# Moving the row-of-maxima matmuls ahead of the first scores matmul in an attention kernel

## The chip, the cores and the metric

The kernel runs on one core of one Trainium2 chip. The metric is the device time of one execution in microseconds (us), smaller is better; the reported time is the median of several executions. The engines are TensorE (PE, with its weight loads listed apart as PEld), VectorE (DVE), ScalarE (ACT), GpSimd (POOL) and SyncE (SP), which issues the DMAs. They run side by side and meet only at semaphores.

## The reference

Two attention layers work on an image of 2 x 48 x 48 tokens with 384 channels, 12 heads of width 32. The first is a neighbourhood attention (7 x 7 window plus 16 registers), the second, which the change touches, is a full attention over all 2304 tokens of an image with a decomposed relative position bias. Each layer normalises its input in groups and adds its result to it.

```python
def _L1_conv_ref(x, qkv_w, qkv_b, proj_w, proj_b, rel_pos_h, rel_pos_w):
    B, H, W, C = x.shape                       # 2, 48, 48, 384
    qkv = jnp.einsum('bhwc,oc->bhwo', x, qkv_w) + qkv_b
    ...
    attn = jnp.einsum('bqd,bkd->bqk', q, k)
    rel_h = jnp.einsum('bhwc,hkc->bhwk', r_q, Rh)
    rel_w = jnp.einsum('bhwc,wkc->bhwk', r_q, Rw)
    attn = (attn.reshape(B * nh, H, W, H, W) + rel_h[:, :, :, :, None] + rel_w[:, :, :, None, :]).reshape(B * nh, N, N)
    attn = jax.nn.softmax(attn, axis=-1)
    out = jnp.einsum('bqk,bkd->bqd', attn, v)
    ...
    out = jnp.einsum('bhwc,oc->bhwo', out, proj_w) + proj_b
    return out
...
x = x + _L0_conv_ref(_gn(x), ...)
x = x + _L1_conv_ref(_gn(x), ...)
```

## The kernel before

The kernel runs its parts one after the other: the front of layer 0 (normalisation and projections), its attention, its output projection, the front of layer 1, the full attention (`attention_full`), and the last projection. `attention_full` fills the time from about 1240 us to 3000 us.

It goes through 24 stages, one for each head and image (`each_stage`, n = 2h + b). A stage has six units of 384 queries, and a unit nine steps (`PAIRS`), so that a stage has 54 (`STEPS`). A step k treats two tiles of 128 keys. On each engine the order of the work is the order in which it is written; a wait holds up all that is written behind it on the same engine.

What happens to a unit of 384 queries, engine by engine:

- Maxima, 12 steps ahead (`AHEAD`). TensorE computes scores for the maxima in two "max pieces" of 384 columns a step (`max_piece`, L1653), 18 to a unit, into two alternating banks of PSUM (`max_acc`). VectorE reads them bank by bank (`maxima`, L1870 for a plain reduction; in every third step ScalarE copies one piece, L1791, and VectorE reduces both together, L1863). Each read counts up the semaphore `bank_read`, for which later max pieces wait. With the last piece of a unit VectorE writes the negated maximum of each query (`neg_max`, L1877), counted by `neg_ready`.
- The row. At the step with k mod 9 = 7 (`ROW_STEP`) TensorE turns the negated maxima into a row by three matmuls of 128 columns against the identity (`row_of_max`, L1666). The row goes into a bank of `max_acc` that the first max piece of the next unit has used in the step before, so TensorE waits for `neg_ready` and for the read of that piece (`bank_read`). ScalarE copies the row into the operand `q_b` (`place_row`, L1776, counted by `row_copied`), ahead of the exponential of the same step. The fourth max piece of the next unit waits for `row_copied`, and so do the scores of the new unit, two steps later.
- Scores, exponentials, weighted sum. `scores_of` gives two matmuls of 384 columns for each tile (L1680, L1682); through `q_b` the bias and the negated maximum are included. The first tile of a step waits for `prob_ready`, the exponential of two steps before, which frees its banks. ScalarE takes the exponential of both tiles at once (L1805). VectorE (three steps of nine) or GpSimd (six of nine) computes the low part of the probabilities (L1849), and TensorE adds up the weighted values three steps later (`weighted`, L1707 and L1708, 12 small matmuls a step).

Within a step the order on TensorE is: scores of the first tile, the row (one step of nine), scores of the second tile, a max piece, the weighted sum of three steps ago, the second max piece. In every third step the first max piece stands ahead of the second tile's scores.

The diff touches this place:

Of the kernel before, what the change touches and what calls it, by code (L numbers as in the profile page):

```python
# [1435 lines left out]
def attention_full(nc, ctx, x, mixin, dram, sem):  # L1436
# [74 lines left out]
    def ahead(n, k):  # L1511


        m = k + AHEAD
        if m < STEPS:
            return n, m
        return None if is_last(n) else (n + 1, m - STEPS)
# [8 lines left out]
    def is_round(m):  # L1526

        return m % ROUNDS == ROUNDS - 1
# [5 lines left out]
    def row_of(n, k):  # L1534


        unit = k // PAIRS + 1
        if k % PAIRS != ROW_STEP or (is_last(n) and unit == NA):
            return None
        return (n, unit) if unit < NA else (n + 1, 0)  # L1540
# [9 lines left out]
    def is_first(n):  # L1550
        return isinstance(n, int) and n == 0

    def is_last(n):
        return isinstance(n, int) and n == STAGES - 1

    with nc.Block() as block:
# [79 lines left out]
        def _(pe):  # L1636
            def max_piece(n, b, m, part):

                u, j = m // PAIRS, m % PAIRS * STEP_PIECES + part
                g = n * NA + u  # L1640
                behind_row = not (isinstance(g, int) and g == 0)
                before = j - 2 if j >= 2 else j + UNIT_PIECES - 2
                if behind_row and j == 3:
                    pe.wait_ge(row_copied, g)
                elif behind_row and j == 2:
                    pe.wait_ge(bank_read, g * UNIT_PIECES + 2)
                elif before % 2 == 0 and is_round(before // 2):
                    if due(rounds(g - (j < 2), before // 2)):
                        pe.wait_ge(lead_ready, rounds(g - (j < 2), before // 2))
                elif due(g * UNIT_PIECES + j - 1):  # L1650
                    pe.wait_ge(bank_read, g * UNIT_PIECES + j - 1)
                tile, piece = u * QT + j // PIECES, j % PIECES
                nc.tensor.matmul(max_acc[:, piece_bank(g, u, j), 0:PIECE], q_m[:, b, tile * 128:(tile + 1) * 128],  # L1653
                                 k_m[:, b, piece * PIECE:(piece + 1) * PIECE],
                                 start=True, stop=True).then_inc(bank_filled, 1)

            def row_of_max(n, u):

                g = n * NA + u
                pe.wait_ge(neg_ready, g + 1)  # L1660
                if isinstance(g, int) and g == UNITS - 1:
                    pe.wait_ge(bank_read, g * UNIT_PIECES + UNIT_PIECES - 1)
                else:
                    pe.wait_ge(bank_read, (g + 1) * UNIT_PIECES + 1)
                for t in range(QT):
                    last = nc.tensor.matmul(max_acc[:, u % 2, t * 128:(t + 1) * 128], neg_max[:, t, :], ident[:, :],  # L1666
                                            start=True, stop=True)
                last.then_inc(row_ready, 1)

            def scores_of(n, b, p, j):  # L1670

                a, k = p // PAIRS, p % PAIRS
                if j == 0:
                    if k == 0:
                        pe.wait_ge(row_copied, n * NA + a + 1)
                    if due(n * STEPS + p - 1):
                        pe.wait_ge(prob_ready, n * STEPS + p - 1)
                tile = 2 * k + j
                bank = scores[:, 2 * (p % 2) + j, 0:UNIT]
                nc.tensor.matmul(bank, k_a[:, b, tile * 128:(tile + 1) * 128],  # L1680
                                 q_a[:, b, tile // NA, a * UNIT:(a + 1) * UNIT], start=True, stop=False)
                last = nc.tensor.matmul(bank, k_b[:, tile % NA], q_b[:, b, a * UNIT:(a + 1) * UNIT],  # L1682
                                        start=False, stop=True)
                if j == 1:
                    last.then_inc(score_ready, 1)

            def weighted(n, b, p):


                a, k = p // PAIRS, p % PAIRS  # L1690
                by_dve, by_pool = lows(n, p)
                if k in OF_DVE:
                    pe.wait_ge(low_by_dve, by_dve)
                else:
                    pe.wait_ge(low_by_pool, by_pool)
                if k == 0 and due(n * NA + a - 1):
                    pe.wait_ge(sum_ready, n * NA + a - 1)
                if k == 0:
                    nc.tensor.matmul(out_acc[:, a % 2, 0:QT * VW], ident[:, :], zeros[:, :], start=True, stop=False)
                high = prob[:, (n * STEPS + p) % RING, :].bitcast(BF16)[:, 1::2]  # L1700
                low = prob_low[:, (n * STEPS + p) % RING, :]
                for j in range(2):
                    tile = 2 * k + j
                    for t in range(QT):
                        cut = slice(j * UNIT + t * 128, j * UNIT + (t + 1) * 128)
                        dst = out_acc[:, a % 2, t * VW:(t + 1) * VW]
                        nc.tensor.matmul(dst, high[:, cut], v[:, b, tile, :], start=False, stop=False)  # L1707
                        last = nc.tensor.matmul(dst[:, D:VW], low[:, cut], v[:, b, tile, D:VW],  # L1708
                                                start=False, stop=(tile == TILES - 1 and t == QT - 1))
                last.then_inc(prob_used, 1)  # L1710
# [10 lines left out]
            def stage(h, b):  # L1721
                n = h * B + b
                pe.wait_ge(main_in[b], (h + 1) * MAIN)
                for k in range(STEPS):
                    if k + AHEAD == STEPS and not is_last(n):
                        pe.wait_ge(max_in[1 - b], (h + 1 + b) * MAX)
                        pe.wait_ge(rivals_ready, n + 2)
                    later = ahead(n, k)
                    side = b if k + AHEAD < STEPS else 1 - b
                    scores_of(n, b, k, 0)  # L1730
                    coming = row_of(n, k)
                    if coming:
                        row_of_max(*coming)
                    if later and is_round(later[1]):
                        max_piece(later[0], side, later[1], 0)
                    scores_of(n, b, k, 1)
                    if later and not is_round(later[1]):
                        max_piece(later[0], side, later[1], 0)
                    if k >= LAG:
                        weighted(n, b, k - LAG)  # L1740
                    elif not is_first(n):
                        weighted(n - 1, 1 - b, k - LAG + STEPS)
                    if later:
                        max_piece(later[0], side, later[1], 1)

            pe.wait_ge(consts_in, CONSTS)
            pe.wait_ge(zeros_ready, 1)
            each_stage(pe, stage)
            for k in range(STEPS - LAG, STEPS):
                weighted(STAGES - 1, 1, k)  # L1750
# [421 lines left out]
```

## Time and profile before

| | |
|---|---|
| three runs | 3099.69, 3111.26, 3110.18 us, median 3110.18 us |
| profiled execution | 3099.69 us, of which the span of instructions 3097.9 us |
| mean granted TensorE clock | 0.958 |
| TensorE matmuls | 2837.3 us busy, 92% of the span |
| TensorE weight loads | 1850.5 us, 60% |
| VectorE | 2449.2 us, 79% |
| ScalarE | 2027.2 us, 65% |
| GpSimd | 1745.6 us, 56% |
| max pieces (L1653) | 2592 matmuls, 327 ns listed for one |
| scores (L1680 and L1682) | 2592 matmuls each, 325 and 327 ns |

The busy share is the part of the span in which an engine has an instruction under way. TensorE's matmuls overlap: the listed time of one includes its way through the array, and the next one may start before it ends, so the distance between starts tells more than the duration. A row of the rows below reads: start, duration, engine, line, operation, what is written and read, shapes, count, and in brackets how long the engine was idle ahead of it and what ended that. "x2" stands for two instructions in a row.

### The profile page before, as it was taken

What the parts mean: (1) busy time and instruction counts of PE and PEld (TensorE: products, weight loads), DVE (VectorE), ACT (ScalarE), POOL (GpSimd) and SP (SyncE); (2) the same over time, 40 slices, a digit from 0 to 9 for tenths busy, and PEclk for the clock granted to TensorE, in tenths of its full rate; (3) what the DMA queues carried; (4) which work ended last, traced back from release to release, by engine and by line L of the source; (5) the groups of instructions that cost most, each with busy time, mean ns of one, the idle gap of its engine ahead of it and who ended that gap; (6) DMA issues with size and microseconds to landing.
All of it is one profiled execution on the core that took longest, in us unless ns stands there. A gap on an engine that the chain in (4) does not pass through costs nothing. (4 is left out here: it accounts for less than half of the span.)

```text
span 3097.9 us, 84223 instructions
## 1 busy us (share of the span) xinstructions
PE 2837.3 (92%) x34200; PEld 1850.5 (60%) x34200; DVE 2449.2 (79%) x5315; ACT 2027.2 (65%) x3866; POOL 1745.6 (56%) x1441
## 2 busy tenths in 40 slices
PE   4895999997769975899999999999999999999988
PEld 2453677774334532566666666666666666666655
DVE  6754788885776633799999989999999999998976
ACT  3333666665434432677777777777777777777776
POOL 3452555553030021577777777777777777777773
PEclk9997999998969986899999999999999999999999
DMA  3425555555707766522233332332222222222215
GB/s 148 160 94 132 138 140 139 138 140 146 248 31 207 213 156 143 148 54 53 54 59 65 64 60 56 59 63 54 54 53 54 54 54 53 54 54 53 54 39 162
DMA packets 219847, 302.00 MB, mean 97 GB/s; under 512 B 134394, under 2 KB 172884, under 8 KB 213972
## 3 DMA queue, kind: packets, MB, share of 16 engines
q1 hardware_dynamic: 219460, 296.62, 39.3%
q8 instruction: 270, 4.42, 0.6%
q14 instruction: 117, 0.96, 0.1%
HBM read 196.56 MB, written 92.64 MB: 93 GB/s over the span
## 5 line engine op out<-in xcount | busy, mean ns | idle before, releaser
L1849 POOL TENSOR_TENSOR fprob_low<-fprob 128x768 f16<-128x768 f32 x864 | 1252.5, 1471 | 499.5 <-ACT fprob L1805 499.5
L1805 ACT ACTIVATE fprob<-fscores 128x768 f32<-128x768 f32 x1296 | 1048.5, 809 | 255.2 <-PE fscores L1682 214.7
L1870 DVE TENSOR_REDUCE fpart_max<-fmax_acc 128x1 f32<-128x384 f32 x1728 | 919.1, 557 | 193.4 <-PE fmax_acc L1653 154.0
L1653 PE MATMUL fmax_acc<-fk_m,fq_m 128*128 128x384 f16 x2592 | 845.6, 327 | 30.8 <-DMA fident<-in_ident 27.6
L1680 PE MATMUL fscores<-fq_a,fk_a 128*128 128x384 f16 x2592 | 841.9, 325 | 10.1 <-DMA fk_m<-in_one_m 10.1
L1682 PE MATMUL fscores<-fq_b,fk_b 97*128 97x384 f16 x2592 | 847.0, 327 | 0.0
L1707 PE MATMUL fout_acc<-fv,fprob 128*128 128x65 f16 x7776 | 610.3, 191 | 5.4 <-POOL fprob_low L1849 3.5
L1708 PE MATMUL fout_acc<-fv,fprob_low 128*128 128x33 f16 x7776 | 593.3, 178 | 2.0 <-issue 2.0
L1707 PEld LDWEIGHTS fout_acc<-fv,fprob 128*128 128x128 bf16 x7776 | 540.8, 97 | 84.2 <-POOL fprob_low L1849 5.6
L1708 PEld LDWEIGHTS fout_acc<-fv,fprob_low 128*128 128x128 f16 x7776 | 486.2, 96 | 79.0 <-issue 2.0
L1849 DVE TENSOR_TENSOR fprob_low<-fprob 128x768 f16<-128x768 f32 x432 | 436.7, 1011 | 6.9 <-ACT fprob L1805 6.9
L1136 POOL TENSOR_TENSOR prob_low<-prob 128x242 f16<-128x242 f32 (+2 forms) x360 | 250.0, 717 | 252.9 <-ACT prob L1094 250.7
L1653 PEld LDWEIGHTS fmax_acc<-fk_m,fq_m 128*128 128x128 f16 x2592 | 250.7, 97 | 200.6 <-DVE fpart_max L1870 99.5
L1682 PEld LDWEIGHTS fscores<-fq_b,fk_b 97*128 97x128 f16 x2592 | 250.5, 97 | 162.7 <-issue 0.8
L1680 PEld LDWEIGHTS fscores<-fq_a,fk_a 128*128 128x128 f16 x2592 | 250.8, 97 | 59.4 <-DMA fk_m<-in_one_m 10.5
L1791 ACT ACTIVATE flead<-fmax_acc 128x384 f32<-128x384 f32 x432 | 210.1, 486 | 85.2 <-PE fmax_acc L1653 85.1
L1863 DVE CUSTOM_DVE_ANT_0 fwinner<-fmax_acc,flead 128x384 bf16<-128x384 f32 x432 | 240.5, 557 | 10.5 <-PE fmax_acc L1653 2.8
L1154 DVE TENSOR_REDUCE tile_max<-max_acc 128x1 f32<-128x282 f32 (+3 forms) x432 | 176.6, 435 | 76.1 <-PE max_acc L922 75.3
L1075 ACT ACTIVATE x<-out_acc 32x384 f32<-32x384 f32 (+1 forms) x288 | 138.8, 482 | 128.5 <-PE out_acc L983 124.7
L1094 ACT ACTIVATE prob<-scores 128x266 f32<-128x266 f32 (+1 forms) x576 | 188.1, 408 | 42.5 <-PE scores L944 38.5
L471 PE MATMUL acc<-x,w_hi 128*128 128x384 f16 (+1 forms) x441 | 152.1, 347 | 52.9 <-POOL x L325 29.2
L943 PE MATMUL scores<-q_a,k_a 128*128 128x57 f16 (+4 forms) x1296 | 174.4, 224 | 27.5 <-DMA q_b<-max_row 26.9
(138 smaller groups left out, 4279.6 us busy)
## 6 DMA issues: line engine op xcount, KB each, us to landing
q_a<-q_hi SPq DMA_DIRECT2D x48, 432.0 KB, 5.8
fq_a<-q_hi SPq DMA_DIRECT2D x48, 432.0 KB, 7.7
q_a<-q_lo SPq DMA_DIRECT2D x24, 432.0 KB, 7.4
row_bias<-bias_slot SPq DMA_DIRECT2D x24, 432.0 KB, 6.9
col_bias<-bias_slot SPq DMA_DIRECT2D x72, 144.0 KB, 4.4
fq_a<-q_lo SPq DMA_DIRECT2D x24, 432.0 KB, 8.6
fq_a<-col_bias SPq DMA_DIRECT2D x24, 432.0 KB, 16.7
fq_b<-row_bias SPq DMA_DIRECT2D x24, 432.0 KB, 5.8
```

Of the source, the lines that this page charges most:

```text
L1094: nc.scalar.activation(dst, src, ACT.Exp).then_inc(prob_ready, 1)
L1136: last = engine.tensor_tensor(prob_low[0:p, k % RING, cut], prob[0:p, k % RING, cut], prob[0:p, k % RING, :].bitcast(BF16)[:, 1::2][:, cut ...
L1653: nc.tensor.matmul(max_acc[:, piece_bank(g, u, j), 0:PIECE], q_m[:, b, tile * 128:(tile + 1) * 128], k_m[:, b, piece * PIECE:(piece + 1) * ...
L1680: nc.tensor.matmul(bank, k_a[:, b, tile * 128:(tile + 1) * 128], q_a[:, b, tile // NA, a * UNIT:(a + 1) * UNIT], start=True, stop=False)
L1682: last = nc.tensor.matmul(bank, k_b[:, tile % NA], q_b[:, b, a * UNIT:(a + 1) * UNIT], start=False, stop=True)
L1707: nc.tensor.matmul(dst, high[:, cut], v[:, b, tile, :], start=False, stop=False)
L1708: last = nc.tensor.matmul(dst[:, D:VW], low[:, cut], v[:, b, tile, D:VW], start=False, stop=(tile == TILES - 1 and t == QT - 1))
L1791: nc.scalar.activation(lead[:, done % 2, :], max_acc[:, piece_bank(g, u, j), 0:PIECE], ACT.Relu).then_inc(lead_ready, 1)
L1805: nc.scalar.activation(prob[:, (n * STEPS + k) % RING, :].rearrange("p (j n) -> p j n", j=2), scores[:, 2 * (k % 2):2 * (k % 2) + 2, 0:UNI ...
L1849: engine.tensor_tensor(prob_low[:, slot, :], prob[:, slot, :], prob[:, slot, :].bitcast(BF16)[:, 1::2], ALU.subtract).then_inc(done, 1)
L1863: nc.vector.tensor_tensor_reduce(out=winner[:, done % 2, :], in0=max_acc[:, piece_bank(g, u, first + 1), 0:PIECE], in1=lead[:, done % 2, : ...
L1870: nc.vector.reduce_max(part_max[:, u % 2, j // PIECES, j % PIECES:j % PIECES + 1], max_acc[:, piece_bank(g, u, j), 0:PIECE], axis=AX.X).th ...
```

## The change

The call of `row_of_max` in the stage loop of TensorE moves from behind the first tile's scores to the head of the step. Nothing else is changed, on TensorE or elsewhere.

```diff
@@ -1722,15 +1722,15 @@
                 n = h * B + b
                 pe.wait_ge(main_in[b], (h + 1) * MAIN)
                 for k in range(STEPS):
+                    coming = row_of(n, k)
+                    if coming:
+                        row_of_max(*coming)
                     if k + AHEAD == STEPS and not is_last(n):
                         pe.wait_ge(max_in[1 - b], (h + 1 + b) * MAX)
                         pe.wait_ge(rivals_ready, n + 2)
                     later = ahead(n, k)
                     side = b if k + AHEAD < STEPS else 1 - b
                     scores_of(n, b, k, 0)
-                    coming = row_of(n, k)
-                    if coming:
-                        row_of_max(*coming)
                     if later and is_round(later[1]):
                         max_piece(later[0], side, later[1], 0)
                     scores_of(n, b, k, 1)
```

On TensorE, at a step with a row, before (from the last matmuls of the step ahead; `fout_acc` is the weighted sum, `fscores` the scores, `fmax_acc` the banks of the maxima):

```order
L1708 MATMUL fout_acc<-fv,fprob_low 128x33
L1653 MATMUL fmax_acc<-fk_m,fq_m 128x384 [waits fbank_read]
L1680 MATMUL fscores<-fq_a,fk_a 128x384 [waits fprob_ready]
L1682 MATMUL fscores<-fq_b,fk_b 128x384
L1666 MATMUL fmax_acc<-fident,fneg_max 128x128 [waits fbank_read,fneg_ready]
L1666 MATMUL fmax_acc<-fident,fneg_max 128x128 x2
L1680 MATMUL fscores<-fq_a,fk_a 128x384
L1682 MATMUL fscores<-fq_b,fk_b 128x384
L1653 MATMUL fmax_acc<-fk_m,fq_m 128x384 [waits fbank_read]
L1707 MATMUL fout_acc<-fv,fprob 128x65 [waits flow_by_dve]
```

The same place on TensorE in the changed kernel:

```order
L1708 MATMUL fout_acc<-fv,fprob_low 128x33
L1653 MATMUL fmax_acc<-fk_m,fq_m 128x384 [waits fbank_read]
L1666 MATMUL fmax_acc<-fident,fneg_max 128x128 [waits fbank_read,fneg_ready]
L1666 MATMUL fmax_acc<-fident,fneg_max 128x128 x2
L1680 MATMUL fscores<-fq_a,fk_a 128x384 [waits fprob_ready]
L1682 MATMUL fscores<-fq_b,fk_b 128x384
L1680 MATMUL fscores<-fq_a,fk_a 128x384
L1682 MATMUL fscores<-fq_b,fk_b 128x384
L1653 MATMUL fmax_acc<-fk_m,fq_m 128x384 [waits fbank_read]
L1707 MATMUL fout_acc<-fv,fprob 128x65 [waits flow_by_dve]
```

The three row matmuls, with their two waits, now stand directly behind the second max piece of the step before, and the two scores matmuls of the first tile stand behind them. ScalarE's order around its copy of the row (L1776) is the same in both kernels:

```order
L1805 ACTIVATE fprob<-fscores 128x768 [waits fprob_used,fscore_ready] x2
L1776 ACTIVATE fq_b<-fmax_acc 1x384 [waits frow_ready]
L1805 ACTIVATE fprob<-fscores 128x768 [waits fprob_used,fscore_ready]
L1791 ACTIVATE flead<-fmax_acc 128x384 [waits fbank_read,fbank_filled]
```

The copy of the row stands between the exponential of the step before and that of its own step; nothing moved there.

## Rows read from the trace of the kernel before

**Rows 1.** Busy time by stretch, second attention; engine columns: busy us (instructions).

```profile
2000.00:2500.00 500.00, 499.54 (x6803) 335.55 (x6802) 453.15 (x984) 392.66 (x697) 366.36 (x253) 1.00 0.29 55
1240.00:1400.00 160.00, 148.98 (x1953) 98.27 (x1953) 132.84 (x288) 114.18 (x200) 105.80 (x73) 0.95 0.39 96
```

**Rows 2.** Groups of instructions, 2000 to 2500 us; columns: busy us, mean ns.

```profile
L1870 DVE TENSOR_REDUCE fpart_max<-fmax_acc 128x1 f32<-128x384 f32 x492 | 261.7, 557 | 43.1 <-PE fmax_acc L1653 32.1
...
L1666 PE MATMUL fmax_acc<-fident,fneg_max 128*128 128x128 f16 x123 | 13.4, 217 | 0.1
```

**Rows 3.** TensorE's matmuls in order of time, around a row.

```profile
2005.00 0.33 PE L1682 MATMUL fscores<-fq_b,fk_b 97*128 97x384 f16 x1
...
2008.30 0.32 PE L1653 MATMUL fmax_acc<-fk_m,fq_m 128*128 128x384 f16 x1
2008.46 0.32 PE L1680 MATMUL fscores<-fq_a,fk_a 128*128 128x384 f16 x1
2008.62 0.33 PE L1682 MATMUL fscores<-fq_b,fk_b 97*128 97x384 f16 x1
2008.87 0.33 PE L1666 MATMUL fmax_acc<-fident,fneg_max 128*128 128x128 f16 x3
2009.03 0.33 PE L1680 MATMUL fscores<-fq_a,fk_a 128*128 128x384 f16 x1
2009.19 0.33 PE L1682 MATMUL fscores<-fq_b,fk_b 97*128 97x384 f16 x1
2009.36 0.33 PE L1653 MATMUL fmax_acc<-fk_m,fq_m 128*128 128x384 f16 x1
```

**Rows 4.** TensorE's weight loads in order of time, at the same row.

```profile
2008.83 0.18 PEld L1666 LDWEIGHTS fmax_acc<-fident,fneg_max 128*128 128x128 f16 x3 [0.27 <-issue]
```

**Rows 5.** VectorE in order of time, from the row to the next.

```profile
2008.08 0.18 DVE L1877 TENSOR_REDUCE fneg_max<-fpart_max 128x3 f16<-128x15 f32 x1
2008.16 1.05 DVE L1870 TENSOR_REDUCE fpart_max<-fmax_acc 128x1 f32<-128x384 f32 x2
2009.72 1.05 DVE L1870 TENSOR_REDUCE fpart_max<-fmax_acc 128x1 f32<-128x384 f32 x2 [0.50 <-PE fmax_acc L1653]
...
2013.84 1.06 DVE L1870 TENSOR_REDUCE fpart_max<-fmax_acc 128x1 f32<-128x384 f32 x2 [0.27 <-PE fmax_acc L1653]
...
2020.43 0.18 DVE L1877 TENSOR_REDUCE fneg_max<-fpart_max 128x3 f16<-128x15 f32 x1
2020.52 0.56 DVE L1870 TENSOR_REDUCE fpart_max<-fmax_acc 128x1 f32<-128x384 f32 x1
```

**Rows 6.** TensorE's matmuls in order of time, around another row.

```profile
2228.37 0.33 PE L1682 MATMUL fscores<-fq_b,fk_b 97*128 97x384 f16 x1
2228.79 0.27 PE L1666 MATMUL fmax_acc<-fident,fneg_max 128*128 128x128 f16 x2
```

**Rows 7.** VectorE in order of time, at that row.

```profile
2228.10 1.01 DVE L1870 TENSOR_REDUCE fpart_max<-fmax_acc 128x1 f32<-128x384 f32 x2
```

**Rows 8.** ScalarE in order of time, around the first row.

```profile
2005.36 0.81 ACT L1805 ACTIVATE fprob<-fscores 128x768 f32<-128x768 f32 x1 [0.59 <-PE fscores L1682]
...
2009.23 0.48 ACT L1776 ACTIVATE fq_b<-fmax_acc 1x384 f16<-1x384 f32 x1 [0.42 <-PE fmax_acc L1666]
2009.74 0.81 ACT L1805 ACTIVATE fprob<-fscores 128x768 f32<-128x768 f32 x1
2010.71 0.49 ACT L1791 ACTIVATE flead<-fmax_acc 128x384 f32<-128x384 f32 x1 [0.16 <-PE fmax_acc L1653]
```

**Rows 9.** VectorE and then TensorE in order of time, at the last row.

```profile
2999.58 0.18 DVE L1877 TENSOR_REDUCE fneg_max<-fpart_max 128x3 f16<-128x15 f32 x1
...
3000.63 0.32 PE L1680 MATMUL fscores<-fq_a,fk_a 128*128 128x384 f16 x1
```

**Rows 10.** The instructions of line 1666, whole execution.

```profile
L1666 PE MATMUL fmax_acc<-fident,fneg_max x432: 216/217/314, 1238.7 to 3001.1; 128*128 128x128 f16 x144
...
  ACT fq_b L1776: 63.5, 143
```

## The prediction

> **What bounds the kernel now.** I read the page first, then the busy time by stretch, then the instructions in order of time on each engine around the place of the change. The page's slices show one long, even stretch from about 1240 us to 3000 us: the second attention. Inside it a window of 500 us [rows 1] has TensorE busy 499.5 us, VectorE 453.2 us, ScalarE 392.7 us and GpSimd 366.4 us, at a granted clock of 1.00, which is the 2.4 GHz level. The window holds 123 row matmuls, three to a unit, so 41 units [rows 2]: a unit lasts 500/41 = 12.2 us.
>
> A busy share of 100% may only be overlap, so I look at the starts. A 384-column matmul is listed as 0.33 us long, but the next starts 0.16 to 0.17 us after it [rows 3]. At that pitch the engine is handed its work without a break, and one place in the unit is an exception: the first row matmul starts 0.25 us after the scores matmul ahead of it (2008.62 to 2008.87), where 0.165 us was due. So 0.08 us is lost there in each unit. The weight load of that row shows the same from its own side, idle for 0.27 us [rows 4].
>
> What ends this wait is the next question. The profile says "issue", which names nobody, so I compare with VectorE. The row waits for two things: the negated maxima and the read of the first max bank of the next unit. The negation (L1877) ends at 2008.08 + 0.18 = 2008.26, long before. The bank read is the first of the pair of L1870 that starts at 2008.16 [rows 5]; one takes 0.56 us (261.7 us over 492 of them [rows 2]), so it ends near 2008.72, and the load starts 0.11 us and the matmul 0.15 us later. In the unit at 2228 us [rows 6, 7] VectorE's pair starts at 2228.10, later against TensorE than usual; there the row comes 0.69 us after the start of the pair, as it comes 0.71 us after it at 2008, while its distance from the preceding scores matmul has grown to 0.42 us (2228.37 to 2228.79). The row follows VectorE's read and not its own queue. This is the reading on which the forecast rests.
>
> Is VectorE early enough to let the row go sooner? It waits for TensorE twice in a unit: 0.50 us at 2009.72, just behind the row, and 0.27 us at 2013.84. After 2013.84 it goes without a listed idle time through to the pair at 2020.52 [rows 5]. So the next row's release is a fixed length of VectorE work, 2020.52 + 0.56 - 2013.84 = 7.2 us, counted from a matmul that TensorE itself hands over. The row's loop is therefore: row, TensorE work to the max piece near 2013.8, 7.2 us of VectorE, next row.
>
> **The change part by part.** It removes and adds no instruction. In 143 of the 144 units (432 row matmuls over 3 [rows 10]), three row matmuls and their two waits move ahead of the first pair of scores matmuls of the same step; the row of the very first unit is in the start-up and stays. ScalarE, VectorE, GpSimd and the DMA queue keep their order.
>
> Step 1, when TensorE arrives. It now comes to the row where it used to start the scores at 2008.46 [rows 3], two matmuls earlier: 0.33 us (2009.03 to 2009.36 is such a pair).
>
> Step 2, when the row may go. The read it needs ends at the same time as before, near 2008.72, since what VectorE does from the last hand-over on stands ahead of the row on TensorE too. The row goes at about 2008.87 again. TensorE now stands still for 0.08 + 0.33 = 0.41 us instead of 0.08 us.
>
> Step 3, what is behind it. The first scores pair has no need of the row (its own wait, for an earlier exponential, is long met), yet it is now queued behind it. It used to fill this time; it now runs from 2009.03, the second pair from 2009.36, the max piece from 2009.69 in place of 2009.36, and all that follows is 0.33 us late, including the piece for which VectorE waits at 2009.72 and the one near 2013.8. VectorE's stretch of 7.2 us begins 0.33 us later too, so the delay comes back whole in the next unit.
>
> Step 4, what is won. The row's result goes to ScalarE (L1776), which waits 0.42 us for it [rows 8]. It comes no earlier, so ScalarE gains nothing before the row. Behind it, the exponential starts at 2009.74, just after the copy; the scores it needs are now late. In another step it starts 0.36 us after the last scores matmul started (2005.00 to 2005.36), so here at 2009.52 + 0.36 = 2009.88, 0.14 us later than now and thus earlier relative to TensorE. ScalarE's next idle time (0.16 us) is a wait for TensorE as well. The work that this frees on ScalarE has no waiter, so nothing is won. ScalarE is the only one that waits for the row [rows 10].
>
> The price of a row lies between 0.33 - 0.27 = 0.06 us, if VectorE's idle time at 2013.84 could be used up, and 0.41 us, if the first scores matmul behind a wait also loses the 0.08 us that shows at the row. I take 0.33 us: behind the row of today the next scores matmul starts 0.16 us after it, with no extra gap [rows 3], and the idle time at 2013.84 is a wait for TensorE, which is itself moved. At the last unit there is no further bank read to wait for; the negation ends at 2999.76 and the scores matmul now first starts at 3000.63 [rows 9], so that row costs nothing. The sum is 142 x 0.33 = **46.9 us**. On the profiled execution (3099.7 us, span 3097.9 us) that gives 3146.6 us. The three runs before were 3099.7, 3110.2 and 3111.3 us, and the trace of one execution shows no reason for their 11 us; on their median the sum is 3110.2 + 46.9 = **3157 us**, 1.5% slower.
>
> **The rivals.** *TensorE has room.* By its busy share VectorE is at 91% and the weight loads are at 335.6/500 = 67% [rows 1]; if the 100% of TensorE were only overlap, the longer stop would be made up before the next row: 0 us, 3110 us. Against it stand the starts, 0.16 us apart all through. The Trainium skill, Perfetto Trace Analysis, section Identifying the Most-Contended Engine, says that matmul busy share is no measure of closeness to the limit and that the engine with the highest occupancy is to be optimised; by that rule VectorE is the bound and the move is free.
>
> *The gap is dispatch.* If the 0.08 us were a fixed cost of an instruction with two waits, the row would be sent off 0.33 us earlier with the same gap: 0 us for TensorE, 3110 us. For it speaks the word "issue"; against it the unit at 2228 us, where the gap is 0.25 us.
>
> *VectorE catches up.* If its 0.27 us of idle time at 2013.84 vanished, each row would cost 0.06 us: 142 x 0.06 = 9 us, 3119 us. It would need the piece at 2013.8 to come no later than now.
>
> *Faster.* If the maxima are ready at the new place, the row goes out at 2008.46, the 0.08 us stop vanishes, and ScalarE's row copy is 0.4 us earlier: 142 x 0.08 = 11 us won, 3099 us. This decides from the point where VectorE's read ends 0.15 us ahead of 2008.46, 0.4 us sooner than it does. No unit that I looked at comes near it.
>
> *The clock falls.* With 0.41 us of idleness in each unit the granted clock might sink as it does from 1240 to 1400 us, to a mean of 0.95 [rows 1], for the 1760 us of the stage: 88 us more, 3245 us. TensorE was idle there for 11 of 160 us, 7%, where stops of 0.41 us in 12.5 make 3%. The Trainium skill, TensorE: Matmul & The Clock Gate, Part 1, says that activity releases the throttle and idleness brings it back.
>
> **How the numbers follow.** The forecast has 0.79; TensorE has room 0.05; dispatch 0.05; VectorE catches up 0.05; faster 0.03; clock 0.03. The forecast's own range goes from the fastest run before plus the sum (3147 us) to the median plus 142 x 0.41 = 58 us (3168 us). To leave out less than 2 in 10 I let it reach down, to 3135 us, for a part of the delay absorbed. About 0.5% (16 us) is what a measurement of this kernel can tell from no change. Slower by more: the forecast, the clock and a little of the partly absorbed case, 0.83. Within: 0.14. Faster: 0.03.
>
> **What would show it.** The distance from the matmul ahead of the row to the row grows from 0.25 to about 0.57 us, the matmul ahead now being the max piece that started at 2008.30 (L1653). The distance from VectorE's pair to the row stays 0.7 us. The unit grows from 12.2 to 12.5 us, so that 500 us hold 40 rows and not 41. VectorE's idle time behind the row grows from 0.50 to about 0.83 us, that at the later hand-over stays 0.27 us; the idle time ahead of the row's weight load grows too, since the last load ahead is now that of the max piece. TensorE's busy share falls by up to 3%. Units of 12.2 us would make the forecast wrong; so would a VectorE read that ends earlier against the preceding matmul.

## The result, and the profile after

The changed kernel takes 3154.16 us (median of four runs, 3150.38 to 3154.73) where the kernel before takes 3106.07 us beside it (four runs, 3099.69 to 3111.26). The ratio is 1.0153, 95% interval 1.0129 to 1.0178: slower by 48 us, where the sum of the forecast was 47 us. As a time 3157 us was forecast, with a range of 3135 to 3168 us. The stretch in which the change acts shows it cleanly. From the first row matmul to the last there are 1762 us before and 1807 us after (1238.7 to 3001 us, and 1250.0 to 3056.8 us), 45 us more; the first row itself came 11 us later in this execution, in parts of the kernel that were not touched.

The head of the page after:

```profile
span 3154.2 us, 84223 instructions
PE 2859.5 (91%) x34200; PEld 1867.9 (59%) x34200; DVE 2443.7 (77%) x5315; ACT 2026.3 (64%) x3866; POOL 1743.4 (55%) x1441
```

TensorE is listed as busy for 22 us longer than before with the same instructions, and still has a smaller share: it stands still more. In the steady window below its share is down by 2%, where up to 3% was named. The window of 500 us that stands for the steady stretch, to be set beside [rows 1] (columns: busy us and instructions of TensorE, its weight loads, VectorE, ScalarE, GpSimd; granted clock, DMA share, GB/s), and its groups beside [rows 2]:

```profile
2000.00:2500.00 500.00, 489.34 (x6609) 329.66 (x6607) 439.12 (x957) 381.16 (x675) 354.80 (x246) 1.00 0.30 58
```

```profile
L1870 DVE TENSOR_REDUCE fpart_max<-fmax_acc 128x1 f32<-128x384 f32 x478 | 254.3, 557 | 56.2 <-PE fmax_acc L1653 44.8
...
L1666 PE MATMUL fmax_acc<-fident,fneg_max 128*128 128x128 f16 x120 | 13.1, 217 | 10.0 <-DVE fpart_max L1870 10.0
```

120 row matmuls are 40 units in 500 us instead of 41. Over the whole stage the median distance from one row to the next is 12.52 us after and 12.19 us before. The granted clock is 1.00 as before. And the page now names the wait: 10.0 us ahead of the row, ended by VectorE's reduction L1870, where before it gave 0.1 us.

TensorE's matmuls around a row, without the small ones, to be set beside [rows 3]:

```profile
2012.06 0.32 PE L1653 MATMUL fmax_acc<-fk_m,fq_m 128*128 128x384 f16 x1
...
2012.88 0.33 PE L1653 MATMUL fmax_acc<-fk_m,fq_m 128*128 128x384 f16 x1
...
2013.38 0.32 PE L1653 MATMUL fmax_acc<-fk_m,fq_m 128*128 128x384 f16 x1
2013.95 0.33 PE L1666 MATMUL fmax_acc<-fident,fneg_max 128*128 128x128 f16 x3 [0.25 <-DVE fpart_max L1870]
2014.11 0.33 PE L1680 MATMUL fscores<-fq_a,fk_a 128*128 128x384 f16 x1
```

The row follows the max piece ahead of it by 2013.95 - 2013.38 = 0.57 us; 0.165 us is its due. Behind it comes the first tile's scores matmul, which had no need to wait. VectorE and ScalarE at the same row, to be set beside [rows 5, 8]:

```profile
2012.56 0.56 DVE L1863 CUSTOM_DVE_ANT_0 fwinner<-fmax_acc,flead 128x384 bf16<-128x384 f32 x1
2013.05 0.08 DVE L1863 DVE_READ_ACCUMULATOR2_ANT fpart_max<- 128x1 f32 x1
2013.16 0.18 DVE L1877 TENSOR_REDUCE fneg_max<-fpart_max 128x3 f16<-128x15 f32 x1
2013.25 1.05 DVE L1870 TENSOR_REDUCE fpart_max<-fmax_acc 128x1 f32<-128x384 f32 x2
```

```profile
2014.31 0.48 ACT L1776 ACTIVATE fq_b<-fmax_acc 1x384 f16<-1x384 f32 x1 [0.42 <-PE fmax_acc L1666]
2014.97 0.81 ACT L1805 ACTIVATE fprob<-fscores 128x768 f32<-128x768 f32 x1 [0.17 <-PE fscores L1682]
```

VectorE's pair starts at 2013.25 and the row 0.70 us later, the distance of [rows 5 to 7]. ScalarE's copy still waits 0.42 us, and its exponential now waits 0.17 us for the scores.

### The profile page after: what moved, and what is told of

Read it like the earlier page. It is cut to its first block and busy times, and to the rows that moved or that the text cites. A ratio compares the mean times of both kernels' runs of the same rounds, so it can differ in the third digit from the quotient of the medians.

```text
span 3154.2 us, 84223 instructions
## 1 busy us (share of the span) xinstructions
PE 2859.5 (91%) x34200; PEld 1867.9 (59%) x34200; DVE 2443.7 (77%) x5315; ACT 2026.3 (64%) x3866; POOL 1743.4 (55%) x1441
## 5 line engine op out<-in xcount | busy, mean ns | idle before, releaser
L1870 DVE TENSOR_REDUCE fpart_max<-fmax_acc 128x1 f32<-128x384 f32 x1728 | 919.2, 557 | 240.4 <-PE fmax_acc L1653 199.1
L1849 DVE TENSOR_TENSOR fprob_low<-fprob 128x768 f16<-128x768 f32 x432 | 427.2, 989 | 6.7 <-ACT fprob L1805 6.7
L1863 DVE CUSTOM_DVE_ANT_0 fwinner<-fmax_acc,flead 128x384 bf16<-128x384 f32 x432 | 241.0, 558 | 13.0 <-PE fmax_acc L1653 2.2
```

Of the source, the lines that this page charges most:

```text
L1849: engine.tensor_tensor(prob_low[:, slot, :], prob[:, slot, :], prob[:, slot, :].bitcast(BF16)[:, 1::2], ALU.subtract).then_inc(done, 1)
L1863: nc.vector.tensor_tensor_reduce(out=winner[:, done % 2, :], in0=max_acc[:, piece_bank(g, u, first + 1), 0:PIECE], in1=lead[:, done % 2, : ...
L1870: nc.vector.reduce_max(part_max[:, u % 2, j // PIECES, j % PIECES:j % PIECES + 1], max_acc[:, piece_bank(g, u, j), 0:PIECE], axis=AX.X).th ...
```

## The experiments

All times are medians; the kernel before, run beside each group on the same chip, has 3106, 3109 and 3107 us. "Unit" is the median distance between the rows of two units in the trace, "gap" the distance from the start of the matmul ahead of the row to the row's start.

| kernel | time | ratio to before (95%) | unit | gap |
|---|---|---|---|---|
| before | 3106 | 1 | 12.19 | 0.24 |
| changed | 3154 | 1.0153 (1.0129 to 1.0178) | 12.52 | 0.57 |
| row_m1: row one matmul earlier than before | 3131 | 1.0077 (1.0062 to 1.0093) | 12.36 | 0.41 |
| row_p1: row one matmul later | 3109 | 1.0007 (0.9997 to 1.0017) | 12.20 | 0.165 |
| row_p2: row two matmuls later | 3133 | 1.0086 (1.0069 to 1.0103) | 12.37 | 0.165 |
| read_twice: first piece read twice | 3174 | 1.0219 (1.0203 to 1.0235) | 12.65 | 0.71 |
| after_17: changed, VectorE relieved | 3159 | 1.0155 (1.0138 to 1.0172) | 12.52 | 0.57 |
| before_17: before, VectorE relieved | 3122 | 1.0043 (1.0029 to 1.0057) | 12.19 | 0.24 |
| before_e: before, first piece earlier | 3107 | 0.9995 (0.9983 to 1.0007) | 12.18 | 0.24 |
| before_e17: both | 3123 | 1.0041 (1.0027 to 1.0056) | 12.18 | 0.24 |
| after_last: changed, relieved, last piece earlier | 3160 | 1.0170 (1.0152 to 1.0188) | 12.53 | 0.57 |
| after_both: and first piece earlier | 3132 | 1.0081 (1.0063 to 1.0099) | 12.34 | 0.38 |
| fill2: two small matmuls ahead of the row | 3106 | 0.9997 (0.9986 to 1.0008) | 12.19 | 0.05 |
| fill4: four small matmuls ahead of it | 3111 | 1.0015 (1.0005 to 1.0026) | 12.23 | 0.03 |

In fill2 and fill4 the matmul ahead is a small one, 0.03 us long from start to start.

**Is the loss proportional to the place?** In row_m1 the row is issued between the two matmuls of the first tile's scores:

```diff
                 nc.tensor.matmul(bank, k_a[:, b, tile * 128:(tile + 1) * 128],
                                  q_a[:, b, tile // NA, a * UNIT:(a + 1) * UNIT], start=True, stop=False)
+                if between:
+                    row_of_max(*between)
                 last = nc.tensor.matmul(bank, k_b[:, tile % NA], q_b[:, b, a * UNIT:(a + 1) * UNIT],
...
-                    scores_of(n, b, k, 0)
-                    coming = row_of(n, k)
-                    if coming:
-                        row_of_max(*coming)
+                    scores_of(n, b, k, 0, row_of(n, k))
```

> The row's three matmuls stand between the two scores matmuls of the first tile, one 384-column matmul (0.165 us) ahead of their place in the kernel before, and one behind that of the changed kernel. Theory (the row's release is a read of VectorE, a fixed 7.2 us behind a hand-over by TensorE): TensorE comes 0.165 us earlier and stands 0.08 + 0.165 = 0.25 us; the unit is 12.19 + 0.165 = 12.35 us long, 142 x 0.165 = 23 us more than before, half of the change's loss. The distance from the matmul ahead to the row is 0.41 us. Rival (dispatch or room on TensorE): a unit of 12.19 us and no change. Rival (the loss comes from the scores' own wait now queued behind the row): the first scores matmul is ahead of the row here, so the loss would be gone: 0 us.

Measured: 25 us over before, a unit of 12.36 us, a gap of 0.41 us. Each matmul that the row is moved ahead of costs its own length, 0.165 us a unit. The scores' own wait is no cause.

**And behind its old place?** row_p1 does the same with the second tile's scores (`scores_of(n, b, k, 1, row_of(n, k))`); row_p2 calls `row_of_max` behind them.

> The row stands between the two scores matmuls of the second tile, 0.165 us behind its place in the kernel before. Theory: the read is done when TensorE arrives, so the stop of 0.08 us is gone and the row starts 0.08 us later than before. ScalarE's copy ends 0.08 us later too, about 0.1 us behind the time at which the fourth max piece wants to load its weights; that piece then waits up to 0.1 us. Both together: between 142 x -0.08 = -11 us and +3 us against the kernel before, 3 us less being my value. Rival (the 0.08 us is a fixed cost of an instruction with two waits): the gap ahead of the row stays at 0.25 us between starts, and the time is that of before or more.

> The row stands behind both scores matmuls of the second tile, 0.33 us behind its place in the kernel before. Theory: no stop at the row, which starts 0.25 us later than before (it saves its 0.08 us stop but has 0.33 us of work ahead); ScalarE's copy ends 0.25 us later and the fourth max piece, due 0.08 us earlier, waits about 0.25 us for it. The unit is about 0.17 us longer: +24 us against before (range 0 to +35). Rival (the earlier the row, the worse, without a second limit): -11 us as for the place one matmul earlier.

TensorE's matmuls in row_p1, without the small ones between 2006.83 and 2007.16:

```profile
2006.17 0.33 PE L1680 MATMUL fscores<-fq_a,fk_a 128*128 128x384 f16 x1
2006.34 0.33 PE L1666 MATMUL fmax_acc<-fident,fneg_max 128*128 128x128 f16 x3
2006.50 0.33 PE L1684 MATMUL fscores<-fq_b,fk_b 97*128 97x384 f16 x1
2006.67 0.33 PE L1653 MATMUL fmax_acc<-fk_m,fq_m 128*128 128x384 f16 x1
...
2007.24 0.34 PE L1653 MATMUL fmax_acc<-fk_m,fq_m 128*128 128x384 f16 x1
```

The row starts 0.17 us after the matmul ahead: with its read done in time, an instruction with two waits leaves no gap at all. So the 0.08 us of the kernel before is a wait. But the gain is given back at once: the fourth max piece was due at 2007.16 and starts at 2007.24, when ScalarE's copy of the row is through. In row_p2, 28 us slower where 24 was expected, the profile names this second wait; its weight loads at that piece:

```profile
2006.71 0.10 PEld L1653 LDWEIGHTS fmax_acc<-fk_m,fq_m 128*128 128x128 f16 x1 [0.19 <-ACT fq_b L1776]
```

The old place of the row is thus the best of the five by the time: earlier it waits for the read, later the max pieces wait for the copy. row_p1 ties with it, +3 us with an interval that holds zero; -3 us was expected.

**Does VectorE's read release the row?** In read_twice VectorE reads the first piece of a unit twice, the first time into a cell that nobody uses:

```diff
                     for j in range(first, first + STEP_PIECES):
                         dve.wait_ge(bank_filled, g * UNIT_PIECES + j + 1)
+                        if j == 0:
+                            nc.vector.reduce_max(spare[:, u % 2:u % 2 + 1],
+                                                 max_acc[:, piece_bank(g, u, 0), 0:PIECE], axis=AX.X)
```

> The kernel before, the row in its old place; VectorE reads the first max piece of each unit twice, the extra read (0.49 us from start to start) going to a spare cell. VectorE's load rises from about 11.1 to 11.6 us of a unit of 12.2 us, so it is not full. Theory: the row's release comes 0.49 us later, TensorE stands 0.08 + 0.49 = 0.57 us: the unit is 12.68 us long, 142 x 0.49 = 70 us more. Rival (dispatch, or room on TensorE): below 5 us, since VectorE has idle time to take it from.

Measured: 68 us more, a unit of 12.65 us, 0.47 us longer (the extra read takes 0.47 us from start to start: 2005.83 to 2006.30). VectorE in read_twice, the row following at 2006.99:

```profile
2005.83 0.55 DVE L1872 TENSOR_REDUCE fspare<-fmax_acc 128x1 f32<-128x384 f32 x1
2006.30 1.01 DVE L1874 TENSOR_REDUCE fpart_max<-fmax_acc 128x1 f32<-128x384 f32 x2
2007.85 0.56 DVE L1874 TENSOR_REDUCE fpart_max<-fmax_acc 128x1 f32<-128x384 f32 x1 [0.54 <-PE fmax_acc L1654]
```

The row is again 0.69 us behind the read that counts, although VectorE is idle for 0.54 us soon after. "Room on TensorE" and "dispatch" fall.

**Is it VectorE's amount of work?** The prediction took the release to be the end of 7.2 us of continuous work on VectorE. The traces so far speak of something else. The first read starts 0.37 us after the first max piece starts (0.364 to 0.370 us in 128 of 129 units of the kernel before and as regularly in the others), and the piece's listed length is 0.33 us: it is handed over one step ahead of the row. So VectorE was relieved of one of three low parts a unit, in the changed kernel (after_17) and in the one before (before_17):

```diff
-    OF_DVE = (1, 4, 7)
+    OF_DVE = (1, 7)
```

> The changed kernel, with the low part of step 4 of nine given to GpSimd, so that VectorE has two low parts a unit instead of three: 0.98 us less work between 2013.84 and the read that releases the row. Theory of the prediction (backlog: the release is 7.2 us of VectorE's work behind a hand-over): the read comes up to 0.9 us earlier, the whole stop of 0.41 us goes, the unit falls from 12.52 to 12.11 us: 142 x 0.41 = 58 us less than the changed kernel, about 3096 us. New theory (hand-over: in all traces so far the read starts 0.365 us after the start of the first max piece of the next unit, so it waits for that matmul, one step ahead of the row): VectorE's load doesn't matter, the unit stays at 12.52 us and the time at 3154 us, within 3 us. GpSimd has then seven low parts of 1.47 us, 10.3 of 12.5 us; if it came late the time would be longer.

> The same relief of VectorE in the kernel before. Backlog: the stop of 0.08 us goes, the unit falls from 12.19 to 12.11 us, 142 x 0.08 = 11 us less, about 3095 us. Hand-over: 12.19 us and 3106 us, within 3 us.

Neither gains. The median unit stays at 12.52 and 12.19 us. VectorE in after_17, around a row that starts at 2100.82:

```profile
2097.48 1.05 DVE L1870 TENSOR_REDUCE fpart_max<-fmax_acc 128x1 f32<-128x384 f32 x2
2099.43 0.56 DVE L1863 CUSTOM_DVE_ANT_0 fwinner<-fmax_acc,flead 128x384 bf16<-128x384 f32 x1 [0.91 <-PE fmax_acc L1653]
2099.91 0.08 DVE L1863 DVE_READ_ACCUMULATOR2_ANT fpart_max<- 128x1 f32 x1
2100.03 0.18 DVE L1877 TENSOR_REDUCE fneg_max<-fpart_max 128x3 f16<-128x15 f32 x1
2100.12 1.05 DVE L1870 TENSOR_REDUCE fpart_max<-fmax_acc 128x1 f32<-128x384 f32 x2
```

Now it stands idle for 0.91 us ahead of the combined reduction (L1863), and everything behind comes when it came before. The 7.2 us are no cause. Both are slower than expected, since one unit in nearly every stage is longer: after_17 by 0.31 us in that unit, with 3159 us for 3154 expected, and before_17 by 0.64 us, with 13 us lost for 0 expected. The last section has what stands in that unit.

**Which handover is it?** Two conditions were left: the first max piece of the next unit, and the negation that stands ahead of its read on VectorE. before_e hands the first piece over 0.33 us earlier:

```diff
-                    if later and is_round(later[1]):
+                    soon = later and (is_round(later[1]) or later[1] % PAIRS == 0)
+                    if soon:
                         max_piece(later[0], side, later[1], 0)
                     scores_of(n, b, k, 1)
-                    if later and not is_round(later[1]):
+                    if later and not soon:
                         max_piece(later[0], side, later[1], 0)
```

> The kernel before, with the first max piece of a unit handed over two matmuls (0.33 us) earlier in its step, ahead of the scores of the second tile; VectorE's load as before. Backlog: nothing changes (12.19 us, 3106 us). Hand-over alone: the read would come 0.33 us earlier and the stop of 0.08 us vanish, -11 us. The traces show a second condition just as late: the negation of the maxima stands ahead of the read on VectorE and starts 0.086 us before it in every unit, so I expect no gain here: 0, with at most 1 us, and 3106 us.

> Both edits together, in the kernel before: the max piece 0.33 us earlier and VectorE relieved of one low part. Now both conditions of the read are eased; VectorE's last combined reduction, which waited 0.085 us for the low part, becomes bound by its own max piece, and the negation and the read follow 0.085 us earlier. Hand-over with the second condition: the read ends 0.08 us earlier, the stop of 0.08 us at the row is gone, the unit is 12.11 us and the time 142 x 0.08 = 11 us below the kernel before, about 3095 us. Backlog: also -11 us. If neither holds: 3106 us.

before_e does as expected, nothing. before_e17 should have gained 11 us by both edits together, and lost 15; its unit is 12.18 us. The 0.085 us by which the reduction was to come forward never came: it starts 0.50 us after the start of the unit's *last* max piece, with and without the low part ahead of it. Why it is 0.50 us here, and 0.37 us from the first piece to its plain read, no run shows. In the changed kernel, shown above, the last piece starts at 2012.06 and the reduction at 2012.56; the accumulator read, the negation and the first read follow at 0.49, 0.11 and 0.09 us, the read takes 0.56 us and the row starts 0.15 us behind it. That is a chain of 1.89 us from a matmul of TensorE to the row. It was tested by handing over that piece earlier, with VectorE relieved, and with the first piece in its place (after_last) or earlier too (after_both):

```diff
+                    last = later and later[1] % PAIRS == PAIRS - 1
+                    if last:
+                        max_piece(later[0], side, later[1], 1)
                     if k >= LAG:
                         weighted(n, b, k - LAG)
...
-                    if later:
+                    if later and not last:
                         max_piece(later[0], side, later[1], 1)
```

Both have GpSimd's other duty, one subtraction a stage on the next stage's keys for the maxima (L1928 in the kernel before), at step 4 * PAIRS - 1 (`RIVALS_STEP`), not 4 * PAIRS - 5.

> The changed kernel, VectorE relieved of one low part (as before, with GpSimd's other duty in a stage moved to a step where it is free), and the last max piece of each unit handed over 0.33 us earlier, ahead of the weighted sum of its step. Third theory (anchor): in all six traces the combined reduction on VectorE starts 0.50 us after the start of the unit's last max piece, and the accumulator read, the negation and the first read follow at fixed distances (0.48, 0.12, 0.09 us), so this matmul sets the release of the row 1.9 us later. With it alone earlier, the negation comes about 0.18 us earlier (ScalarE's copy, which the reduction also needs, becomes the later one), but the first read still waits for its own max piece, which stands where it was, 0.37 us before the read. So: no gain, a unit of 12.52 us, 3154 us. Backlog: about 3096 us, already contradicted.

> As the run before it, with the first max piece of the next unit 0.33 us earlier as well. Anchor: both conditions of the read are eased, the read ends about 0.18 us earlier, TensorE's stop at the row falls from 0.41 to about 0.23 us, the unit from 12.52 to 12.34 us: 142 x 0.18 = 26 us less than the changed kernel, about 3129 us. If the chain does not hang on the last max piece: 3154 us.

VectorE in after_last, where the first piece starts at 2116.99, and in after_both, where it starts at 2111.16 and the row at 2112.37:

```profile
2116.49 0.56 DVE L1866 CUSTOM_DVE_ANT_0 fwinner<-fmax_acc,flead 128x384 bf16<-128x384 f32 x1 [0.73 <-ACT flead L1794]
2116.97 0.08 DVE L1866 DVE_READ_ACCUMULATOR2_ANT fpart_max<- 128x1 f32 x1
2117.09 0.17 DVE L1880 TENSOR_REDUCE fneg_max<-fpart_max 128x3 f16<-128x15 f32 x1
2117.35 1.05 DVE L1873 TENSOR_REDUCE fpart_max<-fmax_acc 128x1 f32<-128x384 f32 x2
```

```profile
2110.99 0.56 DVE L1867 CUSTOM_DVE_ANT_0 fwinner<-fmax_acc,flead 128x384 bf16<-128x384 f32 x1 [0.73 <-ACT flead L1795]
2111.47 0.08 DVE L1867 DVE_READ_ACCUMULATOR2_ANT fpart_max<- 128x1 f32 x1
2111.59 0.17 DVE L1881 TENSOR_REDUCE fneg_max<-fpart_max 128x3 f16<-128x15 f32 x1
2111.68 1.23 DVE L1874 TENSOR_REDUCE fpart_max<-fmax_acc 128x1 f32<-128x384 f32 x2
```

after_last lands at 3160 us, not 3154; one unit in nearly every stage is 0.30 us longer there, as in after_17, so that the new place of GpSimd's duty did not remove it. The others have 12.53 us. The negation is early, but the read stands 0.26 us behind the negation's start instead of 0.09: it waits for its own piece. In after_both both are early, the read follows at 0.09 us, and the gap ahead of the row falls from 0.57 to 0.38 us, the unit from 12.52 to 12.34 us, as expected. By the two ratios, 1.0153 and 1.0081, that is 22 us of the 47 back, 26 expected. Against after_last, from which only the place of the first piece sets it apart, it is 28 us.

**Can the stop of 0.08 us be filled?** Nobody behind the row needs it at once, so the small matmuls of the weighted sum were put ahead, two in fill2, four in fill4:

```diff
+                        weighted(n, b, k - LAG, "first")
                         row_of_max(*coming)
...
-                        weighted(n, b, k - LAG)
+                        weighted(n, b, k - LAG, "rest" if coming else None)
```

(`"first"` issues the matmuls of the first query tile, or of the first two, and `"rest"` the others.)

> The kernel before, the row in its old place, with the first two of the twelve small matmuls of the weighted sum (0.055 us) moved ahead of the row. They have no need of the row, so they fill part of the stop of 0.08 us, while the row starts when it did: the stop falls to 0.03 us, the unit to 12.13 us, 142 x 0.055 = 8 us less than before, about 3098 us. ScalarE's copy ends as before and the fourth max piece is due 0.055 us earlier, within the 0.085 us of slack that the run with the row one matmul later showed. Backlog and anchor agree here; if the stop is dispatch: 0.

> The same with the first four small matmuls (0.11 us) ahead of the row. The stop is gone, the row starts 0.03 us later than before, all else 0.08 us earlier; that uses 0.11 us of the 0.085 us of slack at the fourth max piece, so up to 0.03 us comes back there. The unit is 12.11 to 12.14 us: 7 to 11 us less than before, about 3097 us.

Both expectations missed: fill2 takes as long as the kernel before, and fill4 is 4 us slower. In fill2 the stop at the row is down to 0.02 us, and the unit is 12.19 us as before. What was saved waits one step later. TensorE's weight loads in fill2, at the fifth max piece:

```profile
2017.52 0.09 PEld L1653 LDWEIGHTS fmax_acc<-fk_m,fq_m 128*128 128x128 f16 x1 [0.27 <-DVE fpart_max L1877]
```

The same load sits idle for 0.22 us in the kernel before, and there its matmul follows without a gap; here the matmul starts at 2017.53 where 2017.48 was due. It waits for the bank of the third piece (started 2016.55), which VectorE frees 0.37 + 0.56 us after the start of that piece, whatever TensorE does in between. The small matmuls that were moved ahead of the row had stood between these two pieces. The third and the fifth start 0.987 us apart in the kernel before and 0.979 us in fill2 and fill4 (medians), so there was 0.01 us to save between them, and not 0.055. This wait of 0.05 us stands at just this piece in all 123 units from 1400 to 2900 us. In fill4 it is 0.07 us there and 0.02 us at the fourth piece, and the row itself comes 0.04 us later behind VectorE's read than before, by which the unit is longer. A second round trip between the engines is as tight as the first. Work from another place was not tried in the stop, and none of the versions beats the kernel before.

## Why the prediction was right, and where not

The sum came out: 0.33 us a unit forecast, 0.33 us measured (12.52 - 12.19), 46.9 us forecast and 45 to 48 us measured. Point by point:

- Steps 1 and 2, TensorE comes two matmuls earlier and the row goes when it did. Right: 0.57 us from the matmul ahead, 0.70 us from the read, and row_m1 halves it.
- The cause given in the first part of the prediction, "VectorE's stretch of 7.2 us", was wrong. It was read from [rows 5] as work without a listed idle time. But the listing leaves short waits out, and the starts give them away (in the kernel before, the pair at 2016.48 starts 0.12 us after the end of the instruction ahead of it, 2016.28 + 0.08): in after_17 one of the two low parts in that stretch is gone, and the row doesn't move. What releases it is the last max piece, 1.89 us ahead, and beside it the first max piece of the next unit, each with VectorE's fixed latencies behind it. The prediction had also set the negation aside, as done "long before" the row; but the negation stands directly ahead of the read on VectorE, and before_e shows that it sets the read's start as much as the first piece does. The forecast survived since both models hold the row's time fixed against TensorE's earlier work; they differ in what would help, and there the prediction would have misled (58 us expected from after_17, none found). That the number held does not speak for this cause.
- Step 3, the delay comes back whole in each unit. Right: VectorE's idle time behind the row is 0.83 us and that at the later handover 0.26 us, where 0.83 and 0.27 were named:

```profile
2040.17 1.05 DVE L1870 TENSOR_REDUCE fpart_max<-fmax_acc 128x1 f32<-128x384 f32 x2 [0.83 <-PE fmax_acc L1653]
...
2044.30 1.06 DVE L1870 TENSOR_REDUCE fpart_max<-fmax_acc 128x1 f32<-128x384 f32 x2 [0.26 <-PE fmax_acc L1653]
```

- Step 4, nothing is won on ScalarE. Right: the copy waits 0.42 us as before, the exponential starts 1.02 us after the row where 1.01 us was worked out.
- The last unit costs nothing. Right: its row stands without a gap behind the matmul ahead:

```profile
3056.72 0.18 PE L1708 MATMUL fout_acc<-fv,fprob_low 128*128 128x33 f16 x1
3056.75 0.33 PE L1666 MATMUL fmax_acc<-fident,fneg_max 128*128 128x128 f16 x3
```

- The bounds of the row's price, 0.06 and 0.41 us: the lower one rested on VectorE's idle time being of use, and in after_17 even 0.9 us more of it wasn't; the upper one wanted another 0.08 us behind the row, and the scores matmul follows it by 0.16 us (2013.95 to 2014.11). The rivals: TensorE has room falls with row_m1 and read_twice; dispatch with row_p1; VectorE catches up with after_17; faster with the row that still starts 0.70 us behind the read; the clock stayed at 1.00. By the Trainium skill, Perfetto Trace Analysis, section Identifying the Most-Contended Engine, VectorE with 91% was to be optimised; relieving it gave nothing here, since neither engine's amount of work sets this wait.

## What to carry to other kernels

An instruction that waits belongs where its operand is ready, not as early as it may stand: on an engine that works without a break, each instruction that it is moved ahead of while its operand's time is fixed costs that instruction's own length, every time. Before the source of a wait is called another engine's load, take the starts, look for distances that don't vary from unit to unit, and then change one thing and see which of them stays. In an even loop nearly every distance is fixed, and a fixed one alone proves nothing: the 6.68 us from the later handover on VectorE (2013.84) to the read (2020.52), on which the wrong cause rested, have a median of 6.68 us in the changed kernel and in after_17 too. Only taking work out of it and handing single pieces over earlier showed which matmuls the row hangs on. And a stop removed at one of several round trips may reappear at the next, as the small matmuls in fill2 show; ask which of them is second before counting the gain.

## What the runs showed of the hardware that was not expected

before_17 and before_e17 lost 13 and 15 us with a median unit of 12.19 and 12.18 us. One unit in nearly every stage is 0.64 us longer there. In it GpSimd, held up 0.9 us by its other duty (L1928), is still at its low parts when VectorE begins its own. GpSimd and VectorE in before_17:

```profile
1522.66 2.89 POOL L1849 TENSOR_TENSOR fprob_low<-fprob 128x768 f16<-128x768 f32 x2 [1.06 <-ACT fprob L1805]
1525.51 0.90 POOL L1928 TENSOR_TENSOR fk_m<-fk_m 32x384 f16<-32x384 f16 x1
1526.38 4.30 POOL L1849 TENSOR_TENSOR fprob_low<-fprob 128x768 f16<-128x768 f32 x3
1530.90 3.35 POOL L1849 TENSOR_TENSOR fprob_low<-fprob 128x768 f16<-128x768 f32 x2 [0.21 <-ACT fprob L1805]
```

```profile
1529.61 1.90 DVE L1849 TENSOR_TENSOR fprob_low<-fprob 128x768 f16<-128x768 f32 x1
...
1534.20 0.95 DVE L1849 TENSOR_TENSOR fprob_low<-fprob 128x768 f16<-128x768 f32 x1
```

The low part that starts at 1529.61 takes 1.90 us, the one at 1534.20, with GpSimd idle, 0.95 us. GpSimd's pair that starts at 1530.90, while VectorE's part is under way, takes 3.35 us, the pair at 1522.66 takes 2.89 us. The Trainium skill, SBUF — State Buffer, section SBUF: two separate sides, says that a VectorE instruction with two inputs in SBUF and a GpSimd one that reads SBUF can't have the port pair that they share at once, and that the second waits for the whole of the first; the trace agrees, with 0.95 us more for the one low part, though it doesn't show the block itself. That this is what the 13 and 15 us are made of is read from the trace and was not tested by itself: in before_17 the long unit is the one behind GpSimd's other duty in 21 of 23 stages, and with that duty four steps later, in after_last, VectorE's low part beside it still takes 1.56 us and the unit 12.83 us. In the kernel before, the duty takes 1.62 us and VectorE's low part in the next unit 1.20 us, and the units keep their 12.19 us, in 22 of 23 stages.

The other surprise is how alike the distances are: from the last max piece to the reduction 0.497 to 0.501 us (10th to 90th percentile of the units) in each of the twelve kernels that leave this piece in its place.
